# A third gate bank, and the quantised copy of hmid moved from VectorE to ScalarE

**Profile.** How to read it: one execution, slowest core, us unless ns; L and a number is a source line. 1 busy time by engine, 2 the same in 40 slices (tenths; PEclk the granted TensorE clock), 3 DMA queues, 4 the chain that set the end, 5 groups by cost and what they waited for, 6 DMA issues and landing times.

```text
span 2104.8 us, 17686 instructions; the slowest of 8 cores (2092.0 to 2104.8 us)
## 1 busy us (share of the span) xinstructions
PE 1319.8 (63%) x5801; PEld 555.6 (26%) x5801; DVE 772.6 (37%) x1451; ACT 578.6 (27%) x513; POOL 203.4 (10%) x44
## 2 busy tenths in 40 slices
PE   0072666777766454444651587877877888249999
PEld 0020222222232111111220233333333333014444
DVE  0020233333344344444341256656656655100111
ACT  0000014443424566554001133343333333100000
POOL 0100000000003555555000000000000000000000
PEclk9996977777777666666765699999999999559999
DMA  8724025566532666775019612112112111657764
GB/s 106 95 40 80 20 96 190 196 205 211 203 148 95 232 238 247 250 256 190 20 50 201 133 46 90 46 46 90 46 48 88 45 49 47 129 102 159 160 141 129
DMA packets 309194, 261.32 MB, mean 124 GB/s; under 512 B 262704, under 2 KB 262832, under 8 KB 305840
## 3 DMA queue, kind: packets, MB, share of 16 engines
q10 hardware_dynamic: 144384, 132.13, 22.9%
q1 hardware_dynamic: 160224, 117.56, 18.0%
q0 software_dynamic: 4496, 10.50, 3.8%
HBM read 159.50 MB, written 69.21 MB: 109 GB/s over the span
## 4 chain that ended last, share of the span: by engine, by line
PE 41%; DVE 15%; DMA 11%; ACT 9%; DVEq 8%; ACTq 6%; issue 5%; SPq 4%; POOLq 0%
DVEq L68 8%; PE pbV L1035 8%; PE pbA L1026 7%; PE pbA L557 6%; ACTq L68 5%; PE pbV L1185 5%; PE pbA L1185 5%; PE pbV L557 3%; ACT tq L1079 3%; DMA wdT<-s_dq 3%; PE pbA L252 3%; DMA wfqT<-s_wfq 3%; ACT pwq L510 2%; SPq L825 2%; DVE sq_scr L338 2%
## 5 line engine op out<-in xcount | busy, mean ns | idle before, releaser
L1035 PE MATMUL pbV<-wuT,aq2T 128*128 128x512 bf16 x1024 | 267.8, 407 | 101.0 <-DVE hmid L1049 62.5
L1026 PE MATMUL pbA<-wgT,aq2T 128*128 128x512 bf16 x1024 | 255.6, 393 | 74.9 <-ACT silu_b L1041 26.2
L523 POOL TENSOR_TENSOR pwq<-ppb,pwq 128x4096 bf16<-128x4096 bf16 x24 | 189.8, 7931 | 539.5 <-ACT pwq L510 539.5
L557 PE MATMUL pbA<-wckT,xrT 128*128 128x512 bf16 x512 | 181.9, 519 | 30.6 <-DVE xrT L622 30.6
L1185 PE MATMUL pbA<-wdT,hqT 128*128 128x512 bf16 x512 | 125.8, 398 | 69.6 <-DMA wdT<-s_dq 69.6
L1035 PEld LDWEIGHTS pbV<-wuT,aq2T 128*128 128x128 bf16 x1024 | 103.8, 102 | 242.0 <-issue 135.5
L1049 DVE SCALAR_TENSOR_TENSOR hmid<-pbV,smal,silu_b 128x512 f32<-128x512 f32 x128 | 96.1, 751 | 185.0 <-PE pbV L1035 105.9
L1026 PEld LDWEIGHTS pbA<-wgT,aq2T 128*128 128x128 bf16 x1024 | 101.1, 101 | 214.0 <-issue 112.3
L1041 ACT ACTIVATE silu_b<-pbA,smal 128x512 f32<-128x512 f32 x128 | 88.0, 687 | 130.1 <-PE pbA L1026 87.1
L557 PE MATMUL pbV<-wvT,xrT 128*128 128x512 bf16 x512 | 121.6, 380 | 0.0
L628 DVE TENSOR_REDUCE nmax<-pbA 128x1 f32<-128x1024 f32 x32 | 39.2, 1225 | 212.4 <-PE pbA L563 212.4
(11 more groups left out here) (131 smaller groups left out, 1206.5 us busy)
## 6 DMA issues: line engine op xcount, KB each, us to landing
pchunk<-wg ACTq DMA_DIRECT2D x16, 2048.0 KB, 11.9
pchunk<-wu ACTq DMA_DIRECT2D x16, 2048.0 KB, 12.6
pchunk<-wd ACTq DMA_DIRECT2D x16, 2048.0 KB, 12.3
xt_buf<-x_own SPq DMA_DIRECT2D x32, 512.0 KB, 4.6
s_hq<-hqb SPq DMA_DIRECT2D x16, 1024.0 KB, 6.6
xt_buf<-x_oth SPq DMA_DIRECT2D x16, 512.0 KB, 9.9
s_gq<-pwq SPq DMA_DIRECT2D x8, 1024.0 KB, 9.8
s_uq<-pwq SPq DMA_DIRECT2D x8, 1024.0 KB, 12.1
```

Of the source, the lines that this page charges most:

```text
L523: vW = p.op("gpsimd", lambda e, SGP=SGP, PWQ=PWQ: e.tensor_tensor(PWQ, SGP, PWQ, op=ALU.add), [("cAC", prep2_ac[k])], "cGP", 1)
L557: vlast = pe(lambda e, h=h, c=c, pb=pb, XRT=XRT, wT=wT: e.matmul(pb[:, 512 * h:512 * h + 512], XRT[:, c * 128:(c + 1) * 128], wT[:, c * D ...
L1026: vG = pe(lambda e, c=c, oc=oc, gp=gp, s=s: e.matmul(gp[:, 0:512], aq2T[:, s * D + c * 128:s * D + (c + 1) * 128], wgT[:, c * DI + 512 * o ...
L1035: vU = pe(lambda e, c=c, oc=oc, up_=up_, s=s: e.matmul(up_[:, 0:512], aq2T[:, s * D + c * 128:s * D + (c + 1) * 128], wuT[:, c * DI + 512 ...
```

**Old kernel.**

| what | us |
|---|---|
| median of 3 runs | 2142.95 |
| lowest and highest run | 2099.53, 2161.18 |
| the profiled execution's own time | 2106.37 |
| its span on the slowest core | 2104.8 |
| TensorE matmul busy in the span | 1319.8 |
| VectorE busy | 772.6 |
| ScalarE busy | 578.6 |
| L1026 gate matmuls, busy / idle before | 255.6 / 74.9 |
| L1035 up matmuls, busy / idle before | 267.8 / 101.0 |
| L1049 hmid, busy / idle before | 96.1 / 185.0 |

**Task.**

```python
x = x + attn(layernorm(x), ...)
# MLP on ln = layernorm(x)
def _act_quant(x):
    scale = 127.0 / jnp.clip(jnp.max(jnp.abs(x), axis=-1, keepdims=True), 1e-05)
    return jnp.clip(jnp.round(x * scale), -128.0, 127.0) / scale
gate = jax.nn.silu(_bitlinear(x, w_gate))      # 1024 -> 4096
up = _bitlinear(x, w_up)                       # 1024 -> 4096
return _bitlinear(gate * up, w_down)           # 4096 -> 1024
```

**Modification.** The gate chunks go round three PSUM banks (pbA's two halves and pbK[2]) where they had two. The third block of the context product moves from pbK[2] to the bank of the transposes, pbtr, read as float32; so the context product waits for the copy out of the transposes before it, and the transposes wait for the context block before them. The subtraction of 1536 moves from VectorE to ScalarE, right behind the scaling of the same slice.

```diff
-    GB = [pbA[:, 0:512], pbA[:, 512:D]]
+    GB = [pbA[:, 0:512], pbA[:, 512:D], pbK[2]]
-    gb_free = [pbA_free[:], pbA_free[:]]
+    gb_free = [pbA_free[:], pbA_free[:], [("cDV", kv_evac)]]
+    pbtr32m = pbtr[...].bitcast(F32)
+    CTXB = (pbK[0], pbK[1], pbtr32m)
...
             vC = pe(lambda e, pr=pr, b=b, slot=slot, t=t, s=s: e.matmul(
-                pbK[b][:, slot:slot + 130],
+                CTXB[b][:, slot:slot + 130],
...
                 waits=(ctx_banks_free + [("cDV", vEQT_done),
-                                         (("dLA", "dLA1")[s], eqt_loads[t])])
+                                         (("dLA", "dLA1")[s], eqt_loads[t])]
+                       + ([("cDV", st1v[t - 1]["aqT_ev"])] if t >= 1 else []))
...
-                waits=([("cAC", nonlocal_tr["vAQ"])] + tr_free[:])
+                waits=([("cAC", nonlocal_tr["vAQ"]), ("cDV", ctx_vm[t])]
+                       + tr_free[:])
...
-            gp, up_ = GB[oc % 2], UB[oc % 2]
+            gp, up_ = GB[oc % 3], UB[oc % 2]
+            gbi = oc % 3
...
-                    waits=(([("cDV", aqT_ev)] + gb_free[ss])
+                    waits=(([("cDV", aqT_ev)] + gb_free[gbi])
...
-                waits=([("cDV", vS127h)] if sl_ == 0 else [])
-                + ([("cDV", vHQ)] if sl_ > 0 else []), drain=True)
-            vHQ = dv(lambda e, sl_=sl_, s=s: e.tensor_single_scalar(
+                waits=[("cDV", vS127h)] if sl_ == 0 else (), drain=True)
+            vHQ = ac(lambda e, sl_=sl_, s=s: e.activation(
                 hqb[:, sl_ * D:(sl_ + 1) * D], tq16[:, s * D:(s + 1) * D],
-                1536.0, op=ALU.subtract),
-                waits=[("cAC", vTQh)] + (([("dS2", hq_st.get(t - 1))]
-                                          + dbg_w()) if sl_ == 0 else []),
-                drain=True)
+                ACTF.Copy, bias=-1536.0, scale=1.0),
+                waits=(([("dS2", hq_st.get(t - 1))] + dbg_w())
+                       if sl_ == 0 else ()), drain=True)
...
-        ffnA_last_ac[0] = vTQh
-        ffnA_last_dv[0] = vHQ
+        ffnA_last_ac[0] = vHQ
+        ffnA_last_dv[0] = vDS_last
```

More of the change, by code:

```diff
@@ L869, in emit_ctx @@
                 .rearrange("p (c k) -> p c k", k=2),
-                pbK[b][:, 0:npr * PSTR].rearrange("p (c k) -> p c k", k=PSTR)
+                CTXB[b][:, 0:npr * PSTR].rearrange("p (c k) -> p c k", k=PSTR)
                 [:, :, 128:130]),
@@ L1044, in main_mm @@
                 waits=[("cPE", vG), ("cDV", vGS)] + silu_free[ss], drain=True)
-            gb_free[ss] = [("cAC", vSI)]
+            gb_free[gbi] = [("cAC", vSI)]
             if t == 0 and oc == 0:
@@ L1081, in main_mm @@
                 ACTF.Copy, bias=1536.0, scale=smal[:, sm + 7:sm + 8]),
-                waits=([("cDV", vS127h)] if sl_ == 0 else [])
-                + ([("cDV", vHQ)] if sl_ > 0 else []), drain=True)
-            vHQ = dv(lambda e, sl_=sl_, s=s: e.tensor_single_scalar(
+                waits=[("cDV", vS127h)] if sl_ == 0 else (), drain=True)
+            vHQ = ac(lambda e, sl_=sl_, s=s: e.activation(
                 hqb[:, sl_ * D:(sl_ + 1) * D], tq16[:, s * D:(s + 1) * D],
-                1536.0, op=ALU.subtract),
-                waits=[("cAC", vTQh)] + (([("dS2", hq_st.get(t - 1))]
-                                          + dbg_w()) if sl_ == 0 else []),
-                drain=True)
+                ACTF.Copy, bias=-1536.0, scale=1.0),
+                waits=(([("dS2", hq_st.get(t - 1))] + dbg_w())
+                       if sl_ == 0 else ()), drain=True)
         vHQ_last = vHQ
-        ffnA_last_ac[0] = vTQh
-        ffnA_last_dv[0] = vHQ
+        ffnA_last_ac[0] = vHQ
+        ffnA_last_dv[0] = vDS_last
         if t == 0:
             dbg_store("hmid0", hmid[...], [("cDV", vHM_final)])
-            dbg_store("hq0", hqb[...], [("cDV", vHQ)])
+            dbg_store("hq0", hqb[...], [("cAC", vHQ)])
         hq_st[t] = dma("sync", "dS2", lambda e, t=t: e.dma_start(
@@ L1100, in main_mm @@
             allow_slow_non_contiguous=True),
-            waits=[("cDV", vHQ)])
+            waits=[("cAC", vHQ)])
         ffnA_pe_last[0] = vU
```

**After the run.** Change in run time: -2.1%.

| what | before | after |
|---|---|---|
| median, us (8 runs each) | 2104.59 | 2057.48 |
| lowest and highest run, us | 2099.53, 2161.18 | 2054.22, 2059.80 |
| ratio after / before | | 0.9785 (95% interval 0.9772 to 0.9797) |
| span of the profiled execution, us | 2104.8 | 2052.7 |
| VectorE busy, us | 772.6 | 745.8 |

The kernel is 2.15% faster.

The account below looks back on a forecast made before the run. TensorE was taken to set the pace, idling at tile boundaries. Saving 3.0 + 1.7 + 0.3 - 1.0 = 4.0 us a tile, 60 over 15 tiles, less 2.4 at the end, gave 2106 to 2048; predicted 2050 us, range 2028 to 2092.

Parts of the forecast that it names:

- The main cause: VectorE, freed of slice work, runs its context block while ScalarE quantises, so the block ends near 1419.
- The tile's sum, 4.0 us: First half of the MLP: 3.0 + 1.7 + 0.3 - 1.0 = 4.0 us saved a tile, 60 us over 15 tiles.
- first term: Third up group of a tile: starts 3.0 us earlier than 1426.77, as hmid 0 ends near 1423.7.
- the clock: TensorE at the third up group: the clock survives the one remaining gap of about 2.8 us, giving back 1.7 us.
- a short wait that goes: Around the fifth chunk's groups on TensorE: an existing wait of 0.3 us disappears.
- the table load: Before the fifth up group: the square root's table load, starting near 1427.5, adds about 1 us of new wait.
- ScalarE's chain grows by 2.6 us: ScalarE's slices: 1.15 plus 1.06 us each, about 9.4 us with gaps, so SiLU 0 starts 2.6 us later.
- The context matmuls behind the copy: Tile start: these matmuls (0.63 us) delay the first gate group, hidden because the third up group waits anyway.
- The third bank: Third gate group: with its own bank it no longer waits, leaving one gap of about 2.8 us.
- The end, 2.4 us: End of the stage: the ScalarE chain is 2.4 us longer and nothing hides it, leaving 58 us net.
- The rival of the prediction: ScalarE's longer chain binds: the clock still falls, the table load costs 2 us more; 5 of 60 us left, about 2100.

**Why the prediction was right.**

A tile has eight chunks, and TensorE computes a gate group and an up group of 8 matmuls for each; the third up group is the one of the third chunk. A tile's times are counted from VectorE's copy of the transposes into aq2T at its start. Fourteen tiles have a context block beside them; the last one, tile 15, has none.

**The main cause.** Before the change, VectorE's context block for a later tile (about 5.9 us) stood in program order behind four subtractions, each of which waited for ScalarE's scaling of a slice. hmid of the first chunk came behind that block, and TensorE's third up group waited 4.46 us for it. The change takes the subtractions out of VectorE's queue: the block starts 0.07 us after ScalarE's first slice, and the third up group starts 13.10 us after the copy where it started at 16.01 (means of 14 tiles). A tile takes 35.47 in place of 39.27 us. That this order is the cause, and not VectorE's smaller load, is shown by a kernel that left the subtraction on VectorE, all of it, but put it behind the context block and gave ScalarE four float16 slots: 2014.3 us, ratio to before 0.9576, with VectorE busy 772.9 us against 772.6. How much of that kernel's gain the slots alone would give was not measured. And the order alone does not make the 2.15%: with the move of the subtraction but without the third gate bank the ratio was only 0.9913.

**The tile's sum, 4.0 us.** It measured 3.80 us. Its first term, 3.0 us by which the third up group starts earlier, measured 2.9. The other three, the clock (1.7 back), a short wait that goes (0.3) and the table load (1.0 lost), come to 1.0 together; from the third to the fifth up group a tile took 9.34 us before and 8.42 after, 0.9 less. The point that ScalarE's chain grows by 2.6 us (SiLU 0 starts 9.47 us after the first slice, 6.87 before) and becomes the bound held: with the subtraction left out the kernel took 1988.5 us, and the up groups' waits for hmid fell from 41.1 to 1.0 us. The context matmuls behind the copy start the first gate group some 0.4 us later after the copy (1.29 in most tiles, in place of 0.93 or 0.94), and that is hidden, as said.

**The third bank.** It was said to let the third gate group run without a wait, which it does, at 1431.05. The prediction gave it no price of its own. With the subtraction back on VectorE it was worth almost nothing (0.9977); with the move alone, two banks, the ratio was 0.9913 (two runs); both make 0.9785. So its worth, 1.3%, exists only when ScalarE is the late one. In the kernel with the move alone, the third gate group waited 4.13 us and it and the next group then took 6.14 us at the low clock. A third bank lets a gate group run inside that wait.

**The clock.** The prediction took it that the clock survives the one remaining gap, of about 2.8 us. It never did: in the kernel after, each of the 7 waits of 2.93 to 3.39 us before a third up group was followed by slow matmuls. In the other tiles there was no such gap, since the clock had already fallen at the tile's first gate group, behind 2.05 us of waiting. Three short stretches of one boundary of the first kind (stretch, its us, busy us of PE, PEld, DVE, ACT and POOL, PEclk, DMA share, GB/s):

```profile
1431.00:1432.90 1.90, 1.90 (x9) 0.69 (x7) 0.00 (x0) 1.82 (x2) 0.00 (x0) 1.00 0.00 0
1436.40:1439.00 2.60, 2.60 (x7) 0.94 (x7) 2.22 (x5) 0.00 (x0) 0.00 (x0) 0.50 0.83 219
1440.00:1444.00 4.00, 4.00 (x20) 1.84 (x19) 0.32 (x1) 3.83 (x5) 0.00 (x0) 1.00 0.88 335
```

The clock was at 2.4 GHz before a wait of 3.39 us, at half of that, 1.2 GHz, behind it, and up again by the group after that. The Trainium skill, "TensorE: Matmul & The Clock Gate", section "Wait — 56ns, not 53.3ns?", gives 426.7 ns from matmul to matmul at 512 columns while slow and 215.7 ns at full clock. The trace agrees: weight loads 0.42 to 0.43 us apart behind the wait, and eight matmuls in 1.73 us (216 ns each) elsewhere.

The same view at the first gate group and at the third up group of two tiles in a row, the first of this kind and the second of the other:

```profile
1318.31:1319.91 1.60, 1.60 (x9) 0.72 (x8) 1.45 (x6) 1.52 (x2) 0.00 (x0) 1.00 0.00 0
1330.11:1331.11 1.00, 1.00 (x4) 0.44 (x3) 0.90 (x2) 0.00 (x0) 0.00 (x0) 0.50 0.82 218
1353.85:1355.45 1.60, 1.60 (x5) 0.59 (x4) 1.45 (x6) 1.52 (x2) 0.00 (x0) 0.50 0.00 0
1365.65:1366.65 1.00, 1.00 (x7) 0.45 (x5) 0.90 (x2) 0.00 (x0) 0.00 (x0) 1.00 0.83 218
```

So the clock fell once in every tile of the kernel after: in 7 of 15 at the third up group, in 8 at the first gate group.

The forecast of the time held all the same, because the slow matmuls end in waits that are there anyway. At the first gate group they shorten the third up group's wait to between 1.25 and 1.92 us. At the third up group they fill the wait for the table load at the fifth. Rows of TensorE in the kernel after; the first two are fifth up groups, then come a slow third up group and, of the next tile, a slow first gate group and the third up group behind it:

```profile
1267.21 1.89 PE L1040 MATMUL pbV<-wuT,aq2T 128*128 128x512 bf16 x8 [1.18 <-DVE hmid L1054]
...
1302.39 1.89 PE L1040 MATMUL pbV<-wuT,aq2T 128*128 128x512 bf16 x8 [1.17 <-DVE hmid L1054]
...
1329.34 3.11 PE L1040 MATMUL pbV<-wuT,aq2T 128*128 128x512 bf16 x8 [2.94 <-DVE hmid L1054]
...
1353.14 3.03 PE L1031 MATMUL pbA<-wgT,aq2T 128*128 128x512 bf16 x8
...
1364.87 1.89 PE L1040 MATMUL pbV<-wuT,aq2T 128*128 128x512 bf16 x8 [1.25 <-DVE hmid L1054]
```

From the third up group at 1329.34, which is slow, to the next at 1364.87 no fifth up group waited, and the distance is 35.53 us. From one waiting fifth up group to the next, with no slow third one between them, it is 35.18 us. The clock that falls at the third up group costs 0.35 us a tile there and not 1.7. With the square root's table load taken out, so that no wait lies behind the third up group, such tiles took 1.4 to 1.7 us longer than the others (35.24 and 35.56 us against 33.86). So "1.7 given back, 1.0 for the table" was right as a sum of two terms and wrong as a picture of each tile. That the two errors cancelled is in part luck: the prediction named no wait that would hide the slow matmuls.

**The table load, 1 us a tile.** 1.17 to 1.18 us as a rule (1.52 and 1.53 in two tiles), in 7 tiles of 15. Without the square root the ratio was 0.9707, so 0.8% less than after the change, 16 us. That is more than those 7 waits hold (8.9 us); the rest is that only 2 third up groups were slow there in place of 7, and five tiles at 1.7 us make another 8.4.

**The end, 2.4 us.** This term was too small. From the first of the last four slices to the issue of the next stage's first load it is 5.75 us before (1797.83 to 1803.58) and 8.39 after (1742.12 to 1750.51), 2.6 us more, as said. But tile 15, which has no context block beside it, had nothing to win and took 1.85 us longer from its copy to that slice (33.29 to 35.14), since it too now waits for ScalarE. With 1.0 us in the last stage, whose cause was not looked for, that is 5.5 us in place of 2.4 (4.7 to 7.9 us on the four cores that were compared each with itself). 53.2 - 5.5 is 47.7 us, near the 47.1 us between the medians; the 4.4 us that went ahead of the first copy are left out of this sum, since this part varied from 1.0 to 9.7 us from core to core, and 3.6 of the 4.4 lie ahead of any changed work.

**The rival of the prediction**, a clock that falls and a table load that costs 2 us more: the clock did fall, once in every tile, but the two did not add, and the wait for the table load was 1.2 to 1.5 us where it was there at all.

**What to carry to other kernels.**

When two engines alternate over slices, look at what stands behind the slices in each queue: an independent block behind a ping-pong starts only when the last slice is through. Reordering it, with a slot for each slice, gave twice what moving the work did (0.9576 against 0.9785, both with the third bank; the slots and the order were not tried apart). A further buffer pays only for the wait that comes last: the same bank was worth 0.2% while VectorE was late and 1.3% once ScalarE was. Of two stalls in a row on one engine, price the later one with the earlier one in place; slow matmuls that end inside a wait cost nothing.

**What the runs showed of the hardware that was not expected.**

- The granted clock fell behind short waits, and once in every tile of the kernel after. All 7 waits of 2.93 to 3.39 us before a third up group were followed by slow matmuls. Of the waits of about 2.05 us at the start of the tiles, which look alike, 7 of 14 were; in the kernel without the square root 12 of 14 were, and in the one without the subtraction 2 of 14. What decides it is open. Before the change TensorE waited 1.69 to 1.85 us there, and none of those first gate groups was slow. A row of the kernel without the square root, 3.34 us for a group that takes 1.89; the granted clock from 1420.90 to 1423.50 was 0.50:

```profile
1420.11 0.67 PE L856 MATMUL pbK<-kvs,eqt_ld 128*128 128x130 bf16 x6 [2.05 <-DVE aq2T L1001]
...
1420.79 3.34 PE L1031 MATMUL pbA<-wgT,aq2T 128*128 128x512 bf16 x8
```

- A table load for the square root and the load back for SiLU take 1.28 us each, and the next operation follows at once: the first load starts at 1439.98 and SiLU at 1442.84, 2.86 us for two loads and the square root. The Trainium skill, "ScalarE: Activation LUTs", section "What ACT_TABLE_LOAD costs", gives about 1283 ns for the load, which the trace agrees with, and about 1380 ns of drain on top, 2.66 us a switch. The trace shows no such drain here, and the measurement decides.
- ScalarE's copy with a scale from a tile took 1148 ns for 1024 columns from float32, and that with a constant scale 1.06 us from float16. VectorE does the same subtraction in 0.43 us. So the move put 4 x 1.06 us on ScalarE to take 4 x 0.43 us of work off VectorE, and gained.
